# Order of TensorE's work at the head of each attention turn: two score groups before the placing products and the output's transposes

### What does this kernel compute?

```python
x = x + mla_attention(rmsnorm(x, norm1_w), Wq, Wdkv, Wuk, Wuv, Wo, ln_g, ln_b)
x = x + moe(rmsnorm(x, norm2_w), gate_w, gate_b, W1, b1, W2, b2)
# in mla_attention:
latent = layernorm(x @ Wdkv.T, ln_g, ln_b)
scores = jnp.einsum('bhqd,bhkd->bhqk', q, k) / np.sqrt(HEAD_DIM)
scores = jnp.where(causal, scores, -jnp.inf)
attn = jax.nn.softmax(scores, axis=-1)
# in moe:
top = jnp.argmax(x @ gate_w.T + gate_b, axis=-1)
```

### What does the change do?

TensorE's program for slot 0 gets another order: the transposes of the input first, then the maxima's groups 0 and 1, then the placing products and the transposes of the output. The other slots keep theirs. Since both transposes write the same bank, ScalarE's copy of the first half now also waits until the second transpose is done.

```diff
@@ ScalarE, body
                     if j == 0 and on_(PROJ):
                         s = i + PROJ
+                        if on_(TAIL):
+                            wait(act, "onTp", i + TAIL)
                         copied(s, "a1Tp", ("q_mm", s + -1), a1T[:, :], PS[:, MB, 0:T], "a1T_ready")
@@ TensorE
+            def inputs_T(i, on_):
+                s = i + PROJ
+                if on_(PROJ):
+                    wait(pe, "a1_ready", s)
+                    reader_before(i, on_, ("lg_ready", TAIL - 1), ("la_ready", PROJ - 1))
+                    chain_T(lambda t: a1[:, t, :], MB, 0, D, "a1Tp")
+
             def chains(i, on_, j):
...
                     chain_T(lambda t: on[:, t, :], MB, 1, P, "onTp")
-                if j == 0 and on_(PROJ):
-                    wait(pe, "a1_ready", s)
-                    reader_before(i, on_, ("lg_ready", TAIL - 1), ("la_ready", PROJ - 1))
-                    chain_T(lambda t: a1[:, t, :], MB, 0, D, "a1Tp")
@@ TensorE, body
                     if j == 0:
-                        chains(i, on_, j)
-                    for g in MAXIMA[j][:1] if on_(MAXI) else ():
+                        inputs_T(i, on_)
+                    for g in (MAXIMA[j] if j == 0 else MAXIMA[j][:1]) if on_(MAXI) else ():
                         scores_for_max(i + MAXI, g)
-                    if j > 0:
-                        chains(i, on_, j)
-                    for g in MAXIMA[j][1:] if on_(MAXI) else ():
+                    chains(i, on_, j)
+                    for g in MAXIMA[j][1:] if on_(MAXI) and j > 0 else ():
                         scores_for_max(i + MAXI, g)
```

### Where does the old version spend its time?

One profiled execution on the slowest core, in us unless ns is written; L12 is line 12 of the kernel. 1 busy time (PEld: TensorE's weight loads), 2 busy tenths in 40 slices (PEclk: granted clock), 3 DMA queues, 4 the chain that ended last, 5 costly groups with the idle time before them and its releaser, 6 DMA issues.

```text
span 1330.1 us, 33978 instructions
## 1 busy us (share of the span) xinstructions
PE 1071.1 (81%) x9664; PEld 765.5 (58%) x9664; DVE 969.3 (73%) x2464; ACT 643.7 (48%) x1553; POOL 656.1 (49%) x1056
## 2 busy tenths in 40 slices
PE   3869999999952788888888888888888864999940
PEld 1446566565641465656565565656566544999940
DVE  2759999999844777877877878878788623555547
ACT  2334645546411366656556566566566541444420
POOL 0542322322225476777677677777776553444420
PEclk9879999999985799999999999999999986999985
DMA  7100000000002643433434434434344201121138
GB/s 218 42 4 6 8 8 4 8 5 7 9 4 57 124 101 81 104 93 91 101 85 102 95 90 100 97 84 101 91 93 100 49 15 37 55 59 55 55 109 231
DMA packets 112773, 92.47 MB, mean 70 GB/s; under 512 B 12739, under 2 KB 104547, under 8 KB 109318
## 3 DMA queue, kind: packets, MB, share of 16 engines
q1 hardware_dynamic: 108358, 82.75, 26.1%
q0 software_dynamic: 4352, 8.96, 2.0%
HBM read 51.44 MB, written 39.44 MB: 68 GB/s over the span
## 4 chain that ended last, share of the span: by engine, by line
PE 18%; issue 14%; POOL 12%; DMA 9%; DVE 7%; ACT 7%; SPq 1%; POOLq 1%; ACTq 1%; DVEq 0%
PE PS L1753 5%; PE PS L1740 5%; ACT pexp L1146 4%; DMA qs<-negmax_dram 4%; POOL rt L1066 3%; POOL rows_dram L1113 2%; POOL pexp L1044 2%; DMA o_sb<-y_dram 1%; DVE nm L1286 1%; PE PS L1750 1%; PE PS L1542 1%; ACT parts L1158 1%; DMA parts_dram<-parts 1%; DMA negmax_dram<-nT 1%; DVE parts L1357 1%
## 5 line engine op out<-in xcount | busy, mean ns | idle before, releaser
L1286 DVE TENSOR_REDUCE nm<-PS 128x2 f32<-128x512 f32 (+1 forms) x384 | 255.4, 683 | 77.2 <-PE PS L1582 44.3
L1146 ACT ACTIVATE pexp<-PS 128x512 f32<-128x512 f32 x384 | 214.1, 593 | 115.7 <-PE PS L1542 71.7
L1044 POOL TENSOR_SCALAR_AFFINE_SELECT pexp<-pexp 128x512 f32<-128x512 f32 x256 | 163.3, 638 | 113.9 <-ACT pexp L1146 112.6
L1129 POOL DMA_INDIRECT y_dram<-rt,to x68 | 66.1, 972 | 104.7 <-ACT rt L1245 79.4
L1565 PE MATMUL PS<-pexp,v 128*32 128x256 f32 (+1 forms) x2048 | 110.4, 333 | 1.3 <-ACT o_sb L1152 0.9
L1590 PE MATMUL PS<-ks,qs 128*128 128x256 bf16 x512 | 99.1, 276 | 0.0
L1542 PE MATMUL PS<-qs,ks 128*128 128x256 bf16 x512 | 83.3, 278 | 12.5 <-DMA qs<-negmax_dram 11.5
L1585 PE MATMUL PS<-above_sb,ident_b 128*128 128x256 bf16 x256 | 71.6, 280 | 23.7 <-DVE nm L1286 20.7
L1565 PEld LDWEIGHTS PS<-pexp,v 128*32 128x32 f32 x2048 | 53.8, 109 | 45.3 <-issue 19.2
L569 PE MATMUL PS<-qg_bd,kg 128*128 128x512 f32 x128 | 63.3, 618 | 17.5 <-DVE sg L434 17.0
L1753 PE MATMUL PS<-pexp 128*128 128x128 f32 x544 | 76.9, 285 | 0.0
(11 more groups left out here) (235 smaller groups left out, 2910.2 us busy)
## 6 DMA issues: line engine op xcount, KB each, us to landing
parts_dram<-parts SPq DMA_DIRECT2D x64, 192.0 KB, 2.1
qs<-parts_dram SPq DMA_DIRECT2D x32, 384.0 KB
ks<-parts_dram SPq DMA_DIRECT2D x32, 384.0 KB
parts_dram<-parts SPq DMA_DIRECT2D x64, 128.0 KB, 1.8
pexp<-rows_dram SPq DMA_DIRECT2D x68, 64.5 KB, 1.8
mod_bc<-rowmod_dram SPq DMA_DIRECT2D x32, 128.0 KB
parts_dram<-parts SPq DMA_DIRECT2D x64, 64.0 KB, 1.5
o_sb<-y_dram SPq DMA_DIRECT2D x16, 256.0 KB, 4.0
```

Source lines behind the costliest of these rows:

```text
L1044: pool.affine_select(out=buf, in_=buf, compare_op=ALU.is_ge, fill=0.0, base=0, pattern=[[0, 4], [1, P]], channel_multiplier=-1).then_inc(S ...
L1129: pool.indirect_dma_start(y_dram[:, :], bass.IndirectOffsetOnAxis(to[n.c % 4][:, 0:1], 0), ys[n.c % 4][:, :], None).then_inc(y_out[n.c % 4 ...
L1146: act.activation(pexp[:, hg % 2, x * 512:(x + 1) * 512], PS[:, PB[g % 2], :], ACT.Exp, scale=float(MD) ** -0.5).then_inc(S["prob_ready"], 1)
L1286: dve.tensor_reduce(to, PS[:, XB[g % 2], :].rearrange("p (h k) -> p h k", h=heads), AX.X, ALU.max, negate=True)\
```

### How fast was the old version?

| | |
|---|---|
| median of 3 runs | 1330.22 us (1327.92 to 1331.62) |
| the profiled execution's own time, its span | 1331.87 us, 1330.1 us |
| TensorE busy (matmul) | 1071.1 us, 81% |
| VectorE busy | 969.3 us, 73% |
| GpSimd busy | 656.1 us, 49% |
| ScalarE busy | 643.7 us, 48% |
| TensorE idle before the placing products (L1618), until VectorE's `on` (L1297), from 470 to 1060 us | 22.0 us in 28 turns |
| granted clock from 470 to 1060 us | full speed (1.00) |

### Faster or slower?

New time over old: 1.0023, so close to no change.

With the change the kernel took 1333.47 us (median of 13 runs, 1331.63 to 1335.56) against 1330.46 us before (13 runs, 1327.92 to 1333.44) on the same chip: a ratio of 1.0023, 95% interval 1.0014 to 1.0033. The profiled execution's span grew from 1330.1 to 1333.6 us, at a granted clock of 0.935 against 0.938 over the span. The change made the kernel slower by 0.2%.

A forecast was written before the change was run, and what follows sets the result against it. VectorE's wait for ScalarE's first part, itself behind GpSimd's rotated keys, was taken to absorb the lead: of 28 x 0.8 = 22 us nearly all reappears later, leaving 3 turns at 0.8, 2.4 us, hence 1328 us, within 1318 to 1336.

The forecast's parts named there:

- the 0.3% that was called likeliest: Whole kernel: a time within 0.3% of the old one, chance 0.48, against 0.35 for faster and 0.17 for slower.
- the terms of the sum: 28 x 0.8 = 22 us leaves TensorE's first wait, nearly all reappears later; 3 of 28 turns keep 0.8 each.
- TensorE's idle time before the placing products fills up: TensorE's 0.78 us wait for `on` each turn is filled by the input's transposes (some 0.25) and the maxima pair (0.88).
- The placing products start 0.34 us later: TensorE, turn shown: placing starts at 729.2 + 0.25 + 0.88 = 730.35 instead of 730.01.
- The copies are 0.1 to 0.2 us later and stay inside ScalarE's slack: ScalarE: the two copies behind the transposes come 0.1 to 0.2 us later, inside its 0.88 us wait for GpSimd's rotated keys.
- VectorE begins its first reduction 1.2 us earlier and loses the lead in its wait for ScalarE's first part of the rotated keys: VectorE, first maxima group: begins about 1.2 us earlier, but then waits for ScalarE's part, already 12.1 us in 25 turns.
- TensorE's lead is lost at the maxima's sixth group, where the wait grows from 0.42 to about 1.2 us: TensorE, the turn's fourth maxima pair: its lead of about 0.8 us ends in the wait for VectorE, 0.42 growing to 1.2.
- A gain of 2.4 us in the turns in which VectorE does not wait for the part: VectorE: in 3 of 28 turns without a wait for ScalarE's part, 0.8 us each remains, 2.4 us in all.
- The strongest way to be slower: later placing and copies reach ScalarE's part: Rotated keys come early in many turns; delays (0.35 at most) reach ScalarE's part and VectorE: 28 x 0.3 = 8 us, 1338 us.

### Why was the prediction wrong?

The prediction was 1328 us, a little faster; the kernel became 0.23% slower (ratio 1.0023, interval 1.0014 to 1.0033). That 1333.47 us still lies inside the stated 1318 to 1336, and the change within the 0.3% that was called likeliest, is luck: what decided the time is not among the terms of the sum.

**The main cause.** The new order made an instruction of GpSimd start ahead of a small one of VectorE and hold it up, on the way to a transfer that TensorE waits for. The new order lets TensorE run about 0.9 us ahead in slots 0 to 2. ScalarE's two exponentials in slot 2 then follow at once instead of waiting 0.42 us for TensorE, and GpSimd, which idled 0.48 us before masking them (zeroing those of keys that come after their query), starts its masking 0.5 us earlier relative to VectorE's work. That brings it 0.02 to 0.12 us ahead of VectorE's cast of the row numbers. The cast reads and writes two elements a partition and takes 0.17 us; with the masking under way it takes 0.53 to 0.64 and ends 0.02 to 0.04 us behind it. In the kernel before this happened in 6 of the 21 turns from 566 to 993 us, after the change in 20 of 21. Behind the cast, in VectorE's order, stands the last part of the keys, behind that its store, and behind that in SyncE's queue the readback of the maxima, without which TensorE can't start the next batch's exponential scores: 0.33 and 0.43 us later in two turns of three, 0.10 earlier in the third, 3.85 us over the 21 turns. The turns themselves became longer by 3.14 us in all, nearly the whole loss. Holding the masking back until VectorE's last part is done, with nothing else altered, took the new order to 0.9967 of the kernel before (interval 0.9956 to 0.9979), from 1.0023. With the same wait the old order took 0.9977, and the 21 turns took 423.56 us in the new order and 423.64 in the old, where without the wait they took 429.44 and 426.30. Holding TensorE's scores back by 0.9 us brought the new order to 0.9965 (interval 0.9953 to 0.9978), although it only adds a wait; there the cast was back at 0.17 us too, but only about half of the gain is seen in the turns.

By the Trainium skill, page "SBUF — State Buffer", section "Who interferes with whom", VectorE's casts can enter a mode that takes the port pair shared with GpSimd, and whichever of the two starts first keeps it for the whole instruction. The trace agrees with the order of starts for this pair: a cast that starts 0.03 us behind the masking ends 0.04 us after it, and one that starts ahead of it takes 0.17 us, even where it is ahead by only 0.06. Whether this cast of two elements runs in that mode no run here shows.

**Step by step.**

- *TensorE's idle time before the placing products fills up.* Right: 22.0 us of waits in 28 turns went to none, and the pair of groups ran in the gap.
- *The placing products start 0.34 us later.* Right in direction: from the start of `on` they were at 0.57 us before and at 0.73 after, so 0.16 later.
- *The copies are 0.1 to 0.2 us later and stay inside ScalarE's slack.* They began 1.28 us after `on` instead of 1.37, so no later at all, and the slack was 0.97 us instead of 0.88. The new wait of TensorE for the copy cost 5.0 us in 26 turns out of a lead it had to spare.
- *VectorE begins its first reduction 1.2 us earlier and loses the lead in its wait for ScalarE's first part of the rotated keys.* Right: it began 0.49 us after `on` instead of 1.81, and this wait grew from 12.1 to 47.9 us.
- *TensorE's lead is lost at the maxima's sixth group, where the wait grows from 0.42 to about 1.2 us.* Right as far as it goes (1.14 us), and what was concluded from it, that no gain reaches anything before it is lost and so nothing else moves, is the step that failed: it followed the lead only to where TensorE gives it up. On the way there, in slot 2, the lead had reached ScalarE and from it GpSimd, and the sum had no term for what an earlier GpSimd does to VectorE. The runs showed in its place a masking 0.5 us earlier, a cast of 0.53 to 0.63 us instead of 0.17, and a readback 0.33 to 0.43 us later in two turns of three. A row of the kernel before gave warning: a 2-element cast that took 0.63 us in every third turn.
- *A gain of 2.4 us in the turns in which VectorE does not wait for the part.* It did not show. After the change nearly every turn has that wait, and where the pipeline fills one turn had VectorE's `rr`, the subtraction behind that part, 1.2 us earlier after `on` (2.13 instead of 3.37) and the next 0.9 later (6.45 instead of 5.53).
- *The strongest way to be slower: later placing and copies reach ScalarE's part.* It did not happen; the copies began no later, and with the transposes' new order and the waiting copy alone the kernel took 0.9980 of the time before (interval 0.9971 to 0.9989).

What stays open is why the transposes' order alone gains 0.2%, and where the other half of the gain comes from when TensorE's scores are held back.

### What carries over to other kernels?

A lead that an engine gains is not harmless because it is given up later: follow it to every engine that it feeds before that point, and ask beside what these engines' instructions will now run. Where VectorE's and GpSimd's instructions stand close, compare one form's shortest and longest duration over all turns; a small instruction that sometimes takes three times as long, with the other engine's instruction under way each time, points to a collision, and which side of it the chain needs decides who should wait. Here one wait on the engine with slack, 0.78 us of GpSimd's idle time, gave more than the reordering cost.

### What did the runs show of the hardware?

- A cast of 128x2 elements beside a masking of 128x512 took 0.53 to 0.64 us instead of 0.17 when it started behind it: the cost is what is left of the other engine's instruction, not the cast's own size. The layer norm's pair of scalings (`xn`) took 0.99 us instead of 0.59 when the masking began 0.03 us behind its start.
- Not every instruction of GpSimd held VectorE up. The last part's subtraction of two SBUF tensors (128x256) took its usual 0.41 us in the kernel before, though it began 0.19 us into a GpSimd power of 128x2 whose recorded span is 0.70. Begun 0.04 us into a masking of 128x512, the same subtraction took 0.87 us:

```profile
745.39 0.41 DVE L1357 TENSOR_TENSOR parts<-rr,parts 128x256 bf16<-128x256 f32 x1
...
745.20 0.70 POOL L1037 TENSOR_TENSOR s1r<-s1e,mhalf 128x2 f32<-128x2 f32 x1 [0.15 <-POOL s1e L1034]
...
572.81 0.64 POOL L1044 TENSOR_SCALAR_AFFINE_SELECT pexp<-pexp 128x512 f32<-128x512 f32 x1 [0.54 <-ACT pexp L1146]
572.85 0.87 DVE L1357 TENSOR_TENSOR parts<-rr,parts 128x256 bf16<-128x256 f32 x1 [0.31 <-issue]
```

- Adding a wait to the busiest engine (81% of the span) made the kernel faster by 0.6%, from 1.0023 to 0.9965 of the kernel before, each ratio measured on its own chip.
